# Depthwise 3x3 convolution in fixed point: input scaled by 2^-8, straight programs, paired transfers, later eviction

## The diff under test

The input is scaled by 2^-8 in the first pass, in which a quarter of the grid is taken off as well, so that the high part is a plain conversion to fp16 with a clamp. The subtraction is then high part plus constant minus input. ScalarE makes the low part in one pass on every tile, and VectorE clips this fp16 tile in place, one tile behind. The bands are scaled by 2^8 in return. ScalarE evicts the sums of tile t-2 after the low part of t, where it evicted those of t-1. Every engine's program is straight code, where 14 of the 16 groups of eight tiles ran in loops. The queue issues two loads, then two stores.

The diff, cut to its core:

```diff
-HB, LB, OB = 4, 4, 4
+XB, HB, LB, OB = 8, 4, 4, 4
 PS = 3
-ON_ACT = (2, 6)
+MOVE = 2
+LAG = 2
...
-TO_GRID = 1.5 * 2.0 ** 7
-QUARTER = GRID / 4
-TO_HALF_GRID = 1.5 * 2.0 ** 6
-HALF_TO_GRID = 48.0
+UNIT = 2.0 ** -24 / GRID
+QUARTER = GRID / 4 * UNIT
+TO_HALF_GRID = 1.5 * 2.0 ** 6 * UNIT
+HI_LIMIT = 32752.0 * UNIT
+LO_LOWEST, LO_HIGHEST = LOWEST * UNIT + HI_LIMIT, HIGHEST * UNIT - HI_LIMIT
+BELOW_ONE = 1.0 - 2.0 ** -24
...
 # sync
-            with sp.Fori(0, BODIES - 1) as body:
-                for i in range(STEP):
-                    t = body * STEP + i
-                    sp.wait_ge(lo_ready, t + 1)
-                    sp.dma_start(xb[:, i, :], x_dram[bass.ds((t + STEP) * P, P), :]).then_inc(x_in[i], 16)
-                    store(t, i)
-            for i in range(STEP):
-                store((BODIES - 1) * STEP + i, i)
+            for first in range(0, TILES, MOVE):
+                for t in range(first, first + MOVE):
+                    if t + XB < TILES:
+                        sp.wait_ge(lo_made, t + 1)
+                        load(t + XB)
+                for t in range(first, first + MOVE):
+                    store(t)
...
 # scalar
+            def low_part(t):
+                act.wait_ge(rest_ready, t + 1)
+                if t >= LB:
+                    act.wait_ge(sums_ready, (t + 1 - LB) * CH)
+                nc.scalar.activation(lo[:, t % LB, :], xb[:, t % XB, :], ACT.Copy,
+                                     scale=-BELOW_ONE, bias=-TO_HALF_GRID).then_inc(lo_made, 1)
...
+            for t in range(TILES):
+                low_part(t)
+                if t >= LAG:
+                    evict(t - LAG)
+                if t // STEP + 1 < GROUPS:
+                    evict_bands(t // STEP + 1, t % STEP)
+            for t in range(TILES - LAG, TILES):
+                evict(t)
...
 # vector
+            def shift(t):
+                x = xb[:, t % XB, :]
+                dve.wait_ge(x_in[t % XB], (t // XB + 1) * 16)
+                nc.vector.tensor_scalar(x, x, UNIT, QUARTER, ALU.mult, ALU.subtract).then_inc(x_shifted, 1)
+
+            def high_part(t):
+                dve.wait_ge(x_shifted, t + 1)
+                if t >= HB:
+                    dve.wait_ge(sums_ready, (t + 1 - HB) * CH)
+                nc.vector.tensor_scalar(hi[:, t % HB, :], xb[:, t % XB, :], -HI_LIMIT, HI_LIMIT, ALU.max,
+                                        ALU.min).then_inc(hi_ready, 1)
+
+            def rest(t):
+                x = xb[:, t % XB, :]
+                dve.wait_ge(hi_ready, t + 1)
+                nc.vector.scalar_tensor_tensor(x, hi[:, t % HB, :], -TO_HALF_GRID, x, ALU.add,
+                                               ALU.subtract).then_inc(rest_ready, 1)
+
+            def clip_low(t):
+                part = lo[:, t % LB, :]
+                dve.wait_ge(lo_made, t + 1)
+                nc.vector.tensor_scalar(part, part, LO_LOWEST, LO_HIGHEST, ALU.max, ALU.min).then_inc(lo_ready, 1)
...
+            for t in range(TILES):
+                if t + 1 < TILES:
+                    shift(t + 1)
+                rest(t)
+                if t + 1 < TILES:
+                    high_part(t + 1)
+                if t > 0:
+                    clip_low(t - 1)
...
+            clip_low(TILES - 1)
```

More of the change, by code:

```diff
@@ L33 @@
 IMAGE = OUT_BLOCKS * P // B
-assert IMAGE >= (H + 1) * ROW and IMAGE * B == OUT_BLOCKS * P
-assert HALF <= 512
+assert IMAGE >= (H + 1) * ROW and IMAGE * B == OUT_BLOCKS * P and HALF <= 512
 CH = 3
@@ L42 @@
 STEP = 8
-BODIES = TILES // STEP
-LOOP = (BODIES - 2) // 2
+GROUPS = TILES // STEP
 GROUP = STEP * CH
@@ L52 @@
 ONES = 2 * P + P
-HB, LB, OB = 4, 4, 4
+XB, HB, LB, OB = 8, 4, 4, 4
 PS = 3
-ON_ACT = (2, 6)
-ON_DVE = tuple(i for i in range(STEP) if i not in ON_ACT)
-assert CH == PS and STEP % HB == STEP % LB == STEP % OB == 0
+MOVE = 2
+LAG = 2
+assert TILES % MOVE == 0 and MOVE < XB and MOVE < OB and JOIN * GROUP <= 512 // (PRODUCTS // 2)
 GRID = 2.0 ** -16
 LOWEST, HIGHEST = -2.0 ** 15, 2.0 ** 15 - 1
-TO_GRID = 1.5 * 2.0 ** 7
-QUARTER = GRID / 4
-TO_HALF_GRID = 1.5 * 2.0 ** 6
-HALF_TO_GRID = 48.0
-assert 2 * GRID <= 2.0 ** -15 and 128 < TO_HALF_GRID + HALF_TO_GRID < 256
+UNIT = 2.0 ** -24 / GRID
[4 more added lines that the diff above has]
+BELOW_ONE = 1.0 - 2.0 ** -24
 SHIFT_MIN = -14
@@ L81, in sem @@
             return ctx.enter_context(nc.semaphore(name))
-        xb = sb("xb", [P, STEP, TIN], fp32)
+        xb = sb("xb", [P, XB, TIN], fp32)
         hi = sb("hi", [P, HB, TIN], fp16)
@@ L96, in conv_kernel @@
         band_ps = ctx.enter_context(nc.psum_tensor("band_ps", [P, PRODUCTS, 256], fp32))
-        x_in = [sem(f"x_in{i}") for i in range(STEP)]
+        x_in = [sem(f"x_in{i}") for i in range(XB)]
         w_in = sem("w_in")
@@ L104, in conv_kernel @@
         wd_ready = sem("wd_ready")
-        x_clipped = sem("x_clipped")
+        x_shifted = sem("x_shifted")
         hi_ready = sem("hi_ready")
         rest_ready = sem("rest_ready")
-        floored = sem("floored")
-        act_halved = sem("act_halved")
-        act_floored = sem("act_floored")
+        lo_made = sem("lo_made")
         lo_ready = sem("lo_ready")
@@ L117, in conv_kernel @@
         block = ctx.enter_context(nc.Block())
[L119 to L134, removed]
@@ L136, in dve_floors_upto, with load @@
-        def dve_floors_upto(body, i):
-            return body * len(ON_DVE) + (i + 1 if is_last(body) else ON_DVE.index(i) + 1)
         @block.sync
         def _(sp):
-            sp.dma_start(w0[:, :], w_dram).then_inc(w_in, 16)
[L143 to L149, removed]
-            with sp.Fori(0, BODIES - 1) as body:
-                for i in range(STEP):
-                    t = body * STEP + i
-                    sp.wait_ge(lo_ready, t + 1)
-                    sp.dma_start(xb[:, i, :], x_dram[bass.ds((t + STEP) * P, P), :]).then_inc(x_in[i], 16)
-                    store(t, i)
-            for i in range(STEP):
-                store((BODIES - 1) * STEP + i, i)
+            def load(t):
+                sp.dma_start(xb[:, t % XB, :], x_dram[t * P:(t + 1) * P, :]).then_inc(x_in[t % XB], 16)
@@ new lines, in store @@
+            def store(t):
+                sp.wait_ge(evicted, (t + 1) * CH)
+                sp.dma_start(out_dram[t * P:(t + 1) * P, :], ob[:, t % OB, :]).then_inc(stored[t % OB], 16)
+            sp.dma_start(w0[:, :], w_dram).then_inc(w_in, 16)
+            for t in range(XB):
+                load(t)
+            for first in range(0, TILES, MOVE):
[5 more added lines that the diff above has]
+                    store(t)
@@ L161, in _ @@
             for s in range(OB):
-                sp.wait_ge(stored[s], 16 * (TILES // OB))
+                sp.wait_ge(stored[s], 16 * len(range(s, TILES, OB)))
         @block.scalar
         def _(act):
[L166 to L198, removed]
+            def low_part(t):
[4 more added lines that the diff above has]
+                                     scale=-BELOW_ONE, bias=-TO_HALF_GRID).then_inc(lo_made, 1)
@@ new lines, in evict, with evict_bands @@
+            def evict(t):
+                if t >= OB:
+                    act.wait_ge(stored[t % OB], t // OB * 16)
+                for c in range(CH):
+                    act.wait_ge(sums_ready, t * CH + c + 1)
+                    nc.scalar.activation(
+                        ob[:, t % OB, c * OUT_BLOCKS:(c + 1) * OUT_BLOCKS].rearrange("p (h n) -> p h n", h=2),
+                        sums[:, (t * CH + c) % PS, :, 0:HALF], ACT.Copy).then_inc(evicted, 1)
+            def evict_bands(group, i):
@@ L200, in evict_bands @@
                 act.wait_ge(band_sums, group * STEP + i + 1)
                 nc.scalar.activation(
-                    bands[:, parity, :, i * BATCH:(i + 1) * BATCH].rearrange("p c (n j) -> p c n j", n=PRODUCTS),
+                    bands[:, group % 2, :, i * BATCH:(i + 1) * BATCH].rearrange("p c (n j) -> p c n j", n=PRODUCTS),
                     band_ps[:, :, 0:JOIN * GROUP].rearrange("p n (j c) -> p c n j", c=GROUP),
@@ L209, in _ @@
             for i in range(STEP):
[L210 to L232, removed]
+                evict_bands(0, i)
+            for t in range(TILES):
[6 more added lines that the diff above has]
+                evict(t)
         @block.vector
@@ L263, in quantise_weights @@
                 for j in range(JOIN):
-                    last = nc.vector.tensor_scalar(wd[:, j, some], p, spread[:, j:j + 1], None, ALU.mult)
+                    last = nc.vector.tensor_scalar(wd[:, j, some], p, spread[:, j:j + 1], 1 / UNIT, ALU.mult,
+                                                   ALU.mult)
                 last.then_inc(wd_ready, 1)
[L267 to L276, removed]
-                    dve.wait_ge(sums_ready, (t + 1 - HB) * CH)
[L279 to L286, removed]
-                                               ALU.subtract).then_inc(rest_ready, 1)
@@ L298, in _ @@
+            def clip_low(t):
+                part = lo[:, t % LB, :]
```

(68 more changed lines are left out.)

## What the kernel has to compute

```python
# x: (32, 384, 56, 56) fp32, weight: (384, 1, 3, 3) fp32
delta = 2.0 ** -16; bound = 2.0 ** 15
xq = clip(floor(x / delta) * delta, -bound, bound - 1)
shift = clip(round(log2(abs(w) + 1e-45)), -14, 0)
wq = sign(w) * exp2(shift)
out = conv(xq, wq, stride 1, padding 1, groups 384)      # NCHW, fp32
```

## Where the time went without the edit

| what | value |
|---|---|
| median of three runs | 868.08 us (866.75 to 869.12) |
| the profiled execution | 864.5 us, span 862.7 us |
| VectorE busy | 822.2 us (95%) |
| ScalarE busy | 783.5 us (91%) |
| ScalarE: evictions of sums (L194) | 323.4 us, 384 of 891 ns |
| ScalarE: low parts (L186) | 294.0 us, 128 of 2297 ns |
| ScalarE: bands (L201) | 109.7 us, 128 of 857 ns |
| ScalarE: half-rounding passes (L169, L174) | 69.5 and 69.7 us |
| TensorE busy, mean granted clock | 659.0 us (76%), 0.9 |
| transfers | 320.55 MB, 372 GB/s over the span, 97.1% of the DMA engines' time |
| load, store: issue to landing | 10.2 us, 7.7 us |

### One profiled run, no edit

The page is one execution under the profiler, slowest core; times in us unless marked ns, Lnnn a source line. Parts: engine busy times, 40 slices in busy tenths (PEclk is TensorE's granted clock), DMA queues, the critical chain, the costliest instruction groups (busy, mean ns, idle before and its releaser), DMA issues.

```text
span 862.7 us, 11030 instructions
## 1 busy us (share of the span) xinstructions
PE 659.0 (76%) x3584; PEld 360.8 (42%) x3584; DVE 822.2 (95%) x518; ACT 783.5 (91%) x701; POOL 0.2 (0%) x4
## 2 busy tenths in 40 slices
PE   3777877797777797777987777977778877779776
PEld 1344443454434454344544334543344444345333
DVE  8999999999999999999999999999999999999993
ACT  4898999989999999899989999999999989999976
POOL 0000000000000000000000000000000000000000
PEclk9899898989889988899989889988899889898999
DMA  9899999999999999999999999999999999999965
GB/s 371 321 353 374 353 382 390 389 368 396 382 384 375 386 387 371 381 371 386 384 372 385 391 389 368 386 382 385 372 366 393 382 367 389 394 377 371 390 269 232
DMA packets 37128, 320.55 MB, mean 372 GB/s; under 512 B 4204, under 2 KB 4348, under 8 KB 4348
## 3 DMA queue, kind: packets, MB, share of 16 engines
q1 hardware_dynamic: 36948, 320.34, 97.1%
q10 hardware_dynamic: 168, 0.06, 0.0%
HBM read 160.34 MB, written 160.04 MB: 371 GB/s over the span
## 4 chain that ended last, share of the span: by engine, by line
ACT 37%; PE 35%; issue 22%; DVE 3%; ACTq 1%; DMA 1%; DVEq 0%
PE sums L349 35%; ACT lo L186 12%; ACT ob L194 8%; ACT xb L174 8%; ACT bands L201 5%; ACT xb L169 4%; PE band_ps L330 1%; DVE hi L279 1%; DMA ones<-ones_rows 1%; DVE xb L270 1%; DVE xb L294 0%; ACTq L193 0%; DVE xb L286 0%; ACTq L182 0%; DVE wd L264 0%
## 5 line engine op out<-in xcount | busy, mean ns | idle before, releaser
L349 PE MATMUL sums<-hi,bands 128*128 128x407 f16 x1536 | 431.4, 365 | 183.7 <-ACT lo L186 160.4
L349 PE MATMUL sums<-lo,bands 128*128 128x407 f16 x1536 | 427.5, 363 | 0.0
L194 ACT ACTIVATE ob<-sums 128x814 f32<-128x814 f32 x384 | 323.4, 891 | 50.0 <-PE sums L349 49.9
L286 DVE SCALAR_TENSOR_TENSOR xb<-xb,hi 128x2444 f32<-128x2444 f32 x128 | 345.3, 2698 | 0.0
L186 ACT ACTIVATE lo<-xb 128x2444 f16<-128x2444 f32 x128 | 294.0, 2297 | 11.4 <-DVE xb L294 11.4
L349 PEld LDWEIGHTS sums<-hi,bands 128*128 128x128 f16 x1536 | 154.2, 105 | 319.5 <-issue 218.8
L349 PEld LDWEIGHTS sums<-lo,bands 128*128 128x128 f16 x1536 | 160.4, 104 | 140.8 <-issue 39.3
L279 DVE TENSOR_SCALAR hi<-xb 128x2444 f16<-128x2444 f32 x128 | 182.7, 1428 | 22.8 <-PE sums L349 22.2
L270 DVE TENSOR_SCALAR xb<-xb 128x2444 f32<-128x2444 f32 x128 | 182.6, 1427 | 0.4 <-DMA xb<-x_rows 0.4
L294 DVE TENSOR_SCALAR xb<-xb 128x2444 f32<-128x2444 f32 x98 | 139.8, 1427 | 0.0
L201 ACT ACTIVATE bands<-band_ps 128x768 f16<-128x768 f32 x128 | 109.7, 857 | 11.2 <-PE band_ps L330 11.2
(11 more groups left out here) (9 smaller groups left out, 3.4 us busy)
## 6 DMA issues: line engine op xcount, KB each, us to landing
xb<-x_rows SPq DMA_DIRECT2D x128, 1222.0 KB, 10.2
out_rows<-ob SPq DMA_DIRECT2D x128, 1221.0 KB, 7.7
w<-w_rows SPq DMA_DIRECT2D x1, 108.0 KB
ones<-ones_rows ACTq DMA_DIRECT2D x1, 54.0 KB
spread<-spread_rows ACTq DMA_DIRECT2D x1, 2.2 KB
```

Of the source, the lines that this page charges most:

```text
L194: nc.scalar.activation(ob[:, i % OB, c * OUT_BLOCKS:(c + 1) * OUT_BLOCKS].rearrange("p (h n) -> p h n", h=2), sums[:, c % PS, :, 0:HALF], ...
L286: nc.vector.scalar_tensor_tensor(x, x, -QUARTER, hi[:, i % HB, :], ALU.add, ALU.subtract).then_inc(rest_ready, 1)
L349: last = nc.tensor.matmul(sums[:, c % PS, n, 0:HALF], band, parts[k][:, first:first + HALF], start=(side == 0 and k == 0), stop=(side == 1 ...
```

## A guess before measuring

The prediction took transfers as the limit: 320.5 MB near 395 GB/s, 811 us, plus about 20 us for first load, start and tail, 831 us in the span and some 834 us of time, range 805 to 862 us.

## Timing with the edit

The kernel now needs 47.8% more time.

The changed kernel took 1283.38 us (median of 4 runs, 1282.33 to 1285.62) against 867.53 us for the kernel before: a ratio of 1.478 (95% interval 1.476 to 1.480), 48% slower.

The account below looks back on a forecast made before the run.

Parts of the forecast that it names:

- The step that failed: Sums buffers between TensorE and ScalarE: the later eviction leaves sums and low parts enough buffers, costing one tile at the end.
- VectorE's term: VectorE's passes per tile: 1.34 + 2.62 + 1.34 + 0.7 (fp16 clip, estimated) = 6.0 us, about 770 us in all.
- Two small readings: VectorE in the old kernel: four passes over each of the 128 tiles, and 22.8 us of waits for sums.
- The transfer term: Loads and stores: 320.5 MB become the limit, at a rate near 395 GB/s, 811 us.
- ScalarE's term: ScalarE per tile: three evictions, one low part and one band copy, 3 x 0.89 + 2.30 + 0.86 = 5.8 us.
- The slow case: VectorE's fp16 clip no faster than an fp32 pass: 6.64 us a tile, about 885 us; slower given 0.10.

## Looking back

### Why the prediction was wrong

The forecast was 834 us, faster than before; the kernel took 1283.38 us against 867.53.

**The main cause is the order of ScalarE's work.** Evicting sums two tiles behind puts the eviction of tile t-1 behind the band eviction of tile t and the low part of tile t+1. The band eviction waits for a build that TensorE does only after the matmuls of tile t-1. And tile t can't start before the first sums of tile t-1 are evicted, since the three sums buffers hold just one tile; this last link is read from the kernel and the timeline, as no run had more sums buffers. So the stages run one after the other, 10.19 us a tile: matmuls 5.84, build 0.53, band eviction 0.71, low part 2.13, first eviction and start 0.98. With the eviction put back from two tiles behind to one, and all else as changed, the kernel took 801.72 us. The old kernel with the eviction two tiles behind as its only change took 1326.66 us. With the eviction kept at two but the bands built one tile earlier in seven tiles of eight it took 805.57 us, which shows that the build is the link that closes the loop.

**The step that failed** was the sentence that the later eviction leaves buffers enough and costs one tile at the end. The step measured 1283.38 - 801.72 = 481.66 us in place of one tile. The forecast counted buffers and each engine's work per tile, and didn't follow the waits of one engine's in-order program through the other's. The old order was safe for a reason that its busy times don't show: the eviction of tile t-1 stood ahead of the band eviction that waits behind the same matmuls.

**The clock made it worse.** In the loop TensorE idles 3.86 us a tile, starts the next matmuls at 2.4 GHz, and after 0.9 us of them gets 1.2 GHz (granted clock 0.51) for 3.5 us. With evictions two behind but ahead of the low part it idles 1.73 us, stays at 2.4 GHz, and does a tile's matmuls in 4.16 us in place of 5.84; that kernel took 846.49 us. Half the clock is thus worth 1.68 of the 10.19 us, and it was in neither the forecast nor the 1030 to 1050 us expected of that kernel. The Trainium skill, "TensorE: Matmul & The Clock Gate", section "HAM oscillation — how this bites in real kernels", describes a kernel that waits in each tile of its loop, so that each next tile starts cold. The trace agrees that every turn pays, with 5.84 against 4.16 us, but not that the tile starts cold: mid-kernel its first 0.9 us had a granted clock of 1.00.

**VectorE's term was right.** The forecast was 6.0 us a tile, with an estimated 0.7 us for the fp16 clip. With the eviction put back to one tile behind, VectorE ran gapless at 6.00 us, and the clip held it 0.70 us. Half the time of an fp32 pass was a guess that came true, as no row of before had a one-input pass on fp16. Two small readings were off, without effect: the old kernel's fourth pass was first said to run on all 128 tiles (98, as the sum had it), and of its 22.8 us of waits 22.2 us were for sums. The Trainium skill, "VectorE: DVE Perf Modes", section "The perf-mode tier table (the rule you actually need)", gives a one-input pass on bf16 in SBUF twice the rate of one on fp32, 693 against 1227 ns for 2048 elements. The trace agrees for fp16: 797 ns against 1426 ns for 2444 elements.

**The transfer term was mis-sized.** The forecast took the transfers as the limit, at about 395 GB/s, from 383 GB/s with the DMA engines always busy. With the eviction put back they moved 421 GB/s at nearly the same busy share (1.01 against 1.00), and VectorE, busy in all of 100 us, set the pace. A share near 1.00 at 383 GB/s was no sign of a ceiling. So even as a forecast for a kernel without the loop, 834 us was 32 us too high against 801.72.

**ScalarE's term was too high, without effect.** The forecast gave ScalarE 5.8 us a tile, from the durations of before. With the bands built one tile earlier it ran a tile's low part, three evictions and band eviction back to back in 5.01 us (428.60 to 433.61 us). ScalarE's work per tile was never the limit; its order was.

**The slow case named was the wrong one.** The forecast's only way to a slower kernel was an fp16 clip at fp32 speed, 885 us. The clip isn't in the loop at all: left out, with the order as changed, the kernel took 1285.89 us.

### What to carry to other kernels

Moving work later in an in-order engine is not free because buffers suffice. Write down what each instruction that now stands ahead of it waits for, follow those waits to the other engine's program, and look whether they come back to the moved work within one buffer's life. Sum such a loop's stages and set that beside the busiest engine's time per tile. In the profile the sign is that all engines idle, here 38 to 48%, and the name given to a wait can be that of a bystander that ends at the same moment: count the tiles from the start, or take the bystander out. Where an idle stretch in the loop also lowers TensorE's clock, taking a stage out of the loop gives back more than the stage, here 3.80 us a tile for one of 2.13.

### What the runs showed of the hardware that was not expected

- Loads and stores together moved 421 GB/s over 100 us, with one core at work. The DMA engines' busy share was 1.01; in the kernel before it was 1.00 at 383 GB/s.
- In a steady loop with 3.86 us idle a tile, TensorE got 1.2 GHz in the middle of the tile's matmuls, and not at their start or end. With 1.73 us idle and the same work per tile its clock was 1.00 from 100 to 780 us.
- Idle time in two pieces did it too: with the bands built one tile earlier, 0.90 us of idle, a build of 0.50 us and 2.45 us of idle were also followed by a granted clock of 0.50.
